# Two TensorE blocks of the next stage placed inside the last period of an attention, and one weight load issued before a wait

**Profiler page.** One profiled execution on the slowest core, in us unless ns is written; L12 is line 12 of the kernel. 1 busy time (PEld: TensorE's weight loads), 2 busy tenths in 40 slices (PEclk: granted clock), 3 DMA queues, 4 the chain that ended last, 5 costly groups with the idle time before them and its releaser, 6 DMA issues.

```text
span 2467.7 us, 55054 instructions
## 1 busy us (share of the span) xinstructions
PE 2331.6 (94%) x19136; PEld 2088.6 (85%) x19136; DVE 1839.8 (75%) x5136; ACT 1275.7 (52%) x3807; POOL 1035.7 (42%) x1090
## 2 busy tenths in 40 slices
PE   4899999999987799999999999899999999999999
PEld 3677887878876678888888887799999999999999
DVE  6777777777777766666666665578878888888876
ACT  2666666566554355555555555333325555555522
POOL 4645545446443545545545545123322222222063
PEclk7999999999998899999999999899999999999999
DMA  4311211211120221221222122122116777677443
GB/s 115 115 44 46 59 45 43 52 46 51 44 86 10 63 56 44 49 56 45 48 56 49 46 54 64 49 69 44 42 35 232 237 231 241 229 231 238 149 121 123
DMA packets 153080, 225.73 MB, mean 91 GB/s; under 512 B 54294, under 2 KB 123174, under 8 KB 142054
## 3 DMA queue, kind: packets, MB, share of 16 engines
q1 hardware_dynamic: 143942, 203.56, 28.2%
q0 software_dynamic: 8864, 18.66, 2.8%
HBM read 159.32 MB, written 27.16 MB: 76 GB/s over the span
## 4 chain that ended last, share of the span: by engine, by line
PE 69%; DVE 13%; POOL 7%; issue 5%; ACT 5%; DMA 1%; SPq 0%; POOLq 0%; DVEq 0%; ACTq 0%
PE bank L55 54%; PE bank L136 7%; PE bank L339 2%; POOL P L1743 2%; PE bank L1252 2%; PE bank L366 1%; PE bank L1292 1%; ACT Ph L621 1%; DVE xe L884 1%; ACT PTh L633 1%; POOL Qn L1768 1%; POOL Qn L1766 1%; DVE tb L1606 1%; DVE Ph L770 1%; POOL xr_lo L1775 1%
## 5 line engine op out<-in xcount | busy, mean ns | idle before, releaser
L1447 ACT ACTIVATE P<-P,mx 128x144 f32<-128x144 f32 x512 | 206.2, 405 | 263.7 <-DVE mx L1568 262.7
L2579 POOL DMA_INDIRECT xE<-d_y,ixs x78 | 111.7, 1432 | 336.2 <-PE bank L136 306.1
L55 PE MATMUL bank<-xD_hi,w1e_lo 128*128 128x256 f32 x880 | 251.1, 285 | 0.0
L55 PE MATMUL bank<-w2e_hi,hrD_hi 128*128 128x256 f32 x880 | 249.0, 283 | 0.0
L55 PE MATMUL bank<-w2e_lo,hrD_hi 128*128 128x256 f32 x880 | 248.9, 283 | 0.0
L55 PE MATMUL bank<-w2e_hi,hrD_lo 128*128 128x256 f32 x880 | 248.9, 283 | 0.0
L1743 POOL TENSOR_TENSOR P<-P,rs 128x512 f32<-128x512 f32 x128 | 133.1, 1040 | 275.2 <-DVE rs L1577 271.7
L55 PE MATMUL bank<-xD_lo,w1e_hi 128*128 128x256 f32 x880 | 245.9, 279 | 0.0
L55 PE MATMUL bank<-xD_hi,w1e_hi 128*128 128x256 f32 x880 | 245.6, 279 | 0.0
L1078 POOL TENSOR_TENSOR xe<-xe 128x704 f32<-128x704 f32 (+3 forms) x64 | 88.4, 1381 | 373.4 <-DVE xe L889 373.1
L2188 ACT ACTIVATE hD<-bank,b1E 128x256 f32<-128x256 f32 x312 | 126.9, 473 | 197.3 <-PE bank L55 188.0
(11 more groups left out here) (324 smaller groups left out, 7990.6 us busy)
## 6 DMA issues: line engine op xcount, KB each, us to landing
w1raw<-in_ew SPq DMA_DIRECT2D x39, 1024.0 KB, 5.8
w2raw<-in_ew SPq DMA_DIRECT2D x39, 1024.0 KB, 4.8
K<-Kn SPq DMA_DIRECT2D x256, 72.0 KB, 2.1
Q<-Qn SPq DMA_DIRECT2D x256, 64.0 KB, 2.0
d_ys<-oE SPq DMA_DIRECT2D x39, 256.0 KB, 2.4
d_rot<-QK SPq DMA_DIRECT2D x16, 512.0 KB, 2.9
Rs<-d_rot SPq DMA_DIRECT2D x64, 128.0 KB, 4.2
b2E<-in_eb SPq DMA_DIRECT2D x39, 128.0 KB, 3.5
```

The lines of the kernel that those rows point to most:

```text
L55: inst = e.matmul(out, l, r, start=k == 0, stop=k == len(pairs) - 1)
L1447: inst = e.activation(P1[t % 2][:, n, :], P1[t % 2][:, n, :], ACT.Exp, bias=mx1[t % 2][:, 2 * g + sg:2 * g + sg + 1], scale=-1.0, accum_ou ...
L2579: e.indirect_dma_start(out=xE[q % 2][c], out_offset=None, in_=d_y, in_offset=bass.IndirectOffsetOnAxis(ap=ixs[r % 4][:, c:c + 1].bitcast(U ...
```

**Old kernel.**

| What | Value |
|---|---|
| median of three runs | 2478.77 us (2477.14 to 2478.88) |
| the profiled execution, its own time | 2469.4 us |
| its span in the profile | 2467.7 us |
| mean granted TensorE clock | 0.979 |
| TensorE matmul busy | 2331.6 us, 94% |
| VectorE busy | 1839.8 us, 75% |
| ScalarE busy | 1275.7 us, 52% |
| GpSimd busy | 1035.7 us, 42% |
| chain that ended last, TensorE's share | 69% |
| chain that ended last, VectorE's share | 13% |

**Task.**

```
x = x + attn0(cond0(x, fside, embed, ids))          # rotated heads, causal softmax
x = x + ffn0(cond2_0(x, ids, W, b))                 # fp4 weights, quantised block by block
x = x + attn1(cond1(x, zX, zY, zR))                 # segments of 128, 16 heads of 64
x = x + ffn1(cond2_1(x))                            # experts, top 2 of 8, plus a shared one

def cond2_1(x):
    h = gelu(x @ fc1_w.T + fc1_b)                   # 256 -> 1024: the "picked up" blocks
    return concat(h @ fc2_w.T + fc2_b, h @ experts_w[ids].T + experts_b[ids])
```

**Patch.** Three edits. The two first blocks of the picked heads move on TensorE from the period after the last (`b == B`, `s == 1`, directly ahead of `back`) into the last period, one after the turn of step 4 and one after that of step 5. On VectorE the splitting of their weights moves from steps 3, 4, 5 to steps 2, 4, 5, and the splitting of X for batch 0 from step 6 to step 3. On the sync queue, block 7 of the raw weights is issued between the write of the first rotated heads and the wait for that write, where it was issued after the four reads that follow the wait.

```diff
-            def rotated(b):
+            def rotated(b, between=None):
 
                 e.wait_ge(g_rot, 2 * b + 2)
                 e.dma_start(d_rot[b].rearrange("q e p n -> p (q e) n"), QK0).then_inc(l_rw, 16)
+                if between is not None:
+                    load_block(between)
                 e.wait_ge(l_rw, 16 * (b + 1))
...
-            rotated(0)
-            for n in range(7, 9):
-                load_block(n)
+            rotated(0, 7)
+            load_block(8)
...
-                    if b == B and s == 1:
-                        picked_up(e, 0, 0)
-                        picked_up(e, 0, 1)
                     if s == 2:
                         back(b - 1, 0)
...
+                    if b == B - 1 and s in (4, 5):
+                        picked_up(e, 0, s - 4)
                     yield
...
-                    if b == B - 1 and 3 <= s < 6:
-                        picked_weights(e, s - 3)
-                    if b == B - 1 and s == 6:
+                    if b == B - 1 and s in (2, 4, 5):
+                        picked_weights(e, (2, 4, 5).index(s))
+                    if b == B - 1 and s == 3:
                         picked_x(e, 0)
```

**After the run.** Change in run time: -0.24%.

The change takes 2470.69 us (median of nine runs, 2467.24 to 2476.82), the kernel before in the same set 2477.88 us (nine runs, 2473.66 to 2480.34). The two medians lie 7.2 us apart; the ratio estimated from all the runs, which is not simply that of the two medians, is 0.9976 with a 95% interval of 0.9967 to 0.9984: 5.9 us faster, 3.9 to 8.2. In a later set (11 runs, further down) the same kernel stands at 0.9988, 0.9979 to 0.9997: 3.0 us faster. The two intervals overlap from 0.9979 to 0.9984. Gains of whole kernels in microseconds are worked out from such ratios throughout.

What follows compares the result with a forecast made beforehand. The prediction held TensorE short of order, not work, at the second attention's end, with picked blocks holding back up. Net 2.1 us there and 0.4 at the start gave 2478.8 - 2.1 - 0.4 = 2476.3; it predicted 2476.0 us, range 2472.0 to 2479.5.

Steps and rivals of the forecast that it cites:

- Direction and bottleneck: End of second attention: picked blocks take 4.9 us, hide about 2.0 us of waiting and hold back up for 2.9 us.
- The last heads come 1.0 us earlier: Last period, step 6: with the split of X gone from before the last pair's reciprocal, the last heads come 1.0 us earlier.
- less if the filled last period keeps the clock up: Back after the move: its 1.8 us cold-clock loss would be smaller if the filled last period keeps TensorE's clock up.
- In the last period they fall where TensorE waits anyway: Last period: the moved picked blocks fall where TensorE waits for the softmax chain, so they cost little there.
- the way to slower that the forecast named: Steps 5 and 6: picked blocks delay scores, 2.5 us each at the lower clock; with cold back 2480.5 us.
- Back pays 1.8 us for a cold start: Back, after 2 us of idling: some 20 matmuls probably take 0.21 us, 20 x 0.09 = 1.8 us lost.
- The start's 0.4 us: Kernel start: block 7's load comes about 2 us earlier, so some 0.4 us of VectorE's 0.49 us wait goes.
- The sum: Whole kernel: 2478.8 - 2.1 (net seam) - 0.4 (start) = 2476.3 us; 2476.0 us was predicted.
- The range: Whole kernel: 2472.0 to 2479.5 us, with chance 0.72 of staying within 0.2%.

**Why the prediction missed its size.**

The main cause of the gain is the seam between the second attention and the last layer. From VectorE's maxima of the pair of heads of step 4 in the last period (the mark) to TensorE's first block of batch 1 of the last layer, it takes 37.9 to 38.0 us in all three traces that have the change's seam and 40.9 to 41.3 us in the four that have the old one, 2.9 to 3.4 us less. With the edits at the seam alone (the picked blocks in the last period, and VectorE's new order of splits) the kernel was 3.7 us faster (0.9985, 0.9977 to 0.9994); with the early load alone it was no faster (1.0002, 0.9994 to 1.0011). The whole change was 5.9 us faster in the first set of runs and 3.0 us in a later one.

- **Direction and bottleneck: right, though the size varies.** The forecast said that the picked blocks held up `back`, the projection of the attention's result, for 2.9 us while hiding only 2.0 us of waiting. TensorE now waits 2.02 us there. With the blocks directly behind back instead, the time from the last heads (the start of OT_lo, their low part) to the addition of back's result to X was 0.8 us shorter than with them ahead of it; with the last period filled in both cases, 1.5 us shorter. Two later traces of the kernel before had more of the blocks at the upper clock, and there they held back for 1.8 us only. That they could go anywhere else was not implied: behind back they delayed the first GELU of the last layer by 6.8 us and the kernel was no faster (1.0009).
- **"The last heads come 1.0 us earlier": the step that failed.** They came 2.1 us earlier than in the trace that the forecast was made from, and 2.7 us earlier than in two later traces of the kernel before. The forecast counted only the reciprocal that no longer waits for the split of X; that was 0.8 us. The other 1.3 us are the turn and the values of the last pair, which ran at the upper clock: from the turn's start to the values' start it took 1.37 us instead of 1.94, and the values themselves 1.08 us instead of 1.84, together 1.33 us. With the blocks computed both early and late, the last heads came 1.8 us earlier than with VectorE's order alone, so the filling does it; in that trace, though, it was the work up to the last reciprocal that ran faster, and the last values themselves took 1.85 us again. Which part gains depends on when the clock changes; that less of the seam runs at the lower level is common to all five traces with the filling (4 to 7 us, against 13 to 17 us in the six without, as twice the missing share of the clock times the length). The forecast used the clock only as a loss behind the move and not as a gain ahead of it, though it named that chance ("less if the filled last period keeps the clock up").
- **"In the last period they fall where TensorE waits anyway": nearly right.** The first block did. The second ran at the lower clock for 2.8 us, so the scores of the last pair came 0.8 us later, and 0.3 us of that reached the last reciprocal. This is the way to slower that the forecast named, in small; its 2480.5 us was also added up too low, as 2476.3 us and twice 2.5 us make 2481.3.
- **"Back pays 1.8 us for a cold start": right in size.** Back took 7.35 us instead of 5.74, 1.6 us more. The way from the last heads to the addition to X shrank by 1.2 us, where 2.9 - 1.8 = 1.1 us was forecast. That they agree so well owes something to the trace that was read: against the two later ones it shrank by 0.2 us only, and the earlier heads carry the rest.
- **The start's 0.4 us: seen in the trace, not in the time.** The load was issued 2.05 us earlier and the reads 0.2 us later, as forecast. VectorE's wait for block 7 is gone, and behind it its instructions start 0.4 to 0.5 us earlier up to 100 us, but the kernel with this part alone is as slow as before.
- **The sum.** Forecast were 2.1 + 0.4 = 2.5 us (2.8 in the number given); the first set measured 5.9, the later one 3.0. With the last heads corrected to 2.1 us the seam's sum is 2.1 + 1.2 = 3.3 us, which is what the trace has. What the first set shows above that is not found in the seam. The gains of the two sets agree only between 3.9 and 5.2 us, so up to 2 us stay open. TensorE stands still for 2.9 to 7.0 us some 90 us behind the seam, in changed and unchanged kernels, and the 900 matmuls from there on take 110.0 to 114.8 us from trace to trace. That spread is large enough to carry the open part, but that it did is not shown: in the three traces with the change's seam this stretch was no shorter (112.7 to 114.8 us).
- **The range** of 2472.0 to 2479.5 us missed 2470.69 us. It was drawn around one median of three runs, but the kernel before alone has medians of 2471.6 to 2477.9 us in the sets measured. Its width covered the mechanism, not the spread. Of the 5.3 us between 2476.0 and 2470.69 us, the failed step explains 1.1 us and the lower median of the kernel before in that set (2477.88 instead of 2478.77) 0.9 us; with both put right the forecast would be 2474.0 us. The cause of the rest stays open.

**What to carry to other kernels.**

A block placed in front of a wait is free only up to the length of that wait (here 4.9 us of work stood before 2.0 us of waiting); compare its length, at the clock that it will really get, with the wait, and look for a gap further upstream. A filler in a thinly used stretch can have a second effect, the clock of what comes next: here it was worth 1.3 us, about as much as the removed obstacle (1.2 us). And a change that moves a few microseconds in a kernel whose clock and stalls vary from run to run is judged by a stretch of equal work between two marks, not by the span.

**What the runs showed of the hardware.**

A stall that depends on the position in TensorE's stream of instructions. In nine traces TensorE stood still for 2.9 to 7.0 us in sum at the same place of its stream (within four matmuls, counted from the end), with no wait that the profile shows. Its clock fell there: from 1635 to 1655 us the granted share was 0.74 to 0.91 in the nine, and 1.00 in two kernels with 24 more matmuls ahead of the place. In these there was no stall, the stretch of 900 matmuls from there on took 104.7 and 104.8 us instead of 110.0 to 114.8, and the kernels were 10 to 13 us faster than the one before (0.9958 and 0.9949), although they do more work. The page counts 2.52 MB in 154 packets on one instruction queue, about 16.4 KB each. The Trainium skill (Runtime: NRT & Kernel Launch, Terms) says that an engine's instruction memory is refilled in 16 KiB blocks; the packets agree with that. But the traces speak against a wait for such a block: in all nine the last packet of an instruction queue had ended 6.4 to 7.7 us before TensorE stopped, and the next one started 6.8 us or more after it went on. What does hold it there stays open.
